# Gated delta rule in a decoder layer: key-head loops of VectorE and ScalarE written out, taps copied a step earlier, two weight splits one level later

**Profiler page.** One profiled execution on the slowest core, in us unless ns is written; L12 is line 12 of the kernel. 1 busy time (PEld: TensorE's weight loads), 2 busy tenths in 40 slices (PEclk: granted clock), 3 DMA queues, 4 the chain that ended last, 5 costly groups with the idle time before them and its releaser, 6 DMA issues. The chain is left out here.

```text
span 2338.8 us, 56010 instructions
## 1 busy us (share of the span) xinstructions
PE 2090.1 (89%) x19136; PEld 1512.8 (65%) x19160; DVE 1779.7 (76%) x4181; ACT 1602.4 (69%) x4506; POOL 703.2 (30%) x610
## 2 busy tenths in 40 slices
PE   5699899899899899999999899668998999747998
PEld 2477677777777777777777777556666666424544
DVE  7677777778778778778778778447888888755997
ACT  3588788788788788778778778446776677633443
POOL 7212112112111121121121121104666666641332
PEclk8799999999999999999999999679999999977999
DMA  3100100000000000000000000062333332113111
GB/s 75 50 10 22 33 9 27 28 9 27 28 9 27 28 9 27 28 18 23 23 18 23 23 18 23 19 192 78 98 100 103 94 96 79 55 56 98 57 56 52
DMA packets 122930, 108.16 MB, mean 46 GB/s; under 512 B 12080, under 2 KB 97072, under 8 KB 122800
## 3 DMA queue, kind: packets, MB, share of 16 engines
q1 hardware_dynamic: 122800, 106.87, 14.7%
HBM read 72.24 MB, written 34.60 MB: 46 GB/s over the span
## 5 line engine op out<-in xcount | busy, mean ns | idle before, releaser
L588 PE MATMUL proj<-xn_hi,w_lo 128*128 x768 | 366.8, 478 | 0.0
L589 PE MATMUL proj<-xn_lo,w_hi 128*128 x768 | 307.3, 400 | 0.0
L590 PE MATMUL proj<-xn_hi,w_hi 128*128 x768 | 306.1, 399 | 0.0
L973 DVE SCALAR_TENSOR_TENSOR qkv<-conv_in,taps,qkv 128x512 f32<-128x512 f32 x384 | 279.6, 748 | 0.0
L1194 POOL TENSOR_TENSOR o_scale<-o_var,neg_half 128x4 f32<-128x4 f32 x68 | 67.6, 1010 | 572.4 <-DVE o_var L994 572.3
L1210 POOL TENSOR_TENSOR k_len<-sumsq,pos_half 128x4 f32<-128x4 f32 x32 | 47.1, 1472 | 599.1 <-DVE sumsq L1141 599.1
L1085 DVE TENSOR_TENSOR i_less_r<-bank_c,join_mask 128x256 f16<-128x256 f32 x330 | 124.4, 417 | 102.7 <-PE bank_c L652 102.1
L892 ACT ACTIVATE inv<-bank_b 128x256 f16<-128x256 f32 x330 | 112.2, 382 | 118.8 <-PE bank_b L673 114.9
L590 PEld LDWEIGHTS proj<-xn_hi,w_hi 128*128 128x128 f32 x768 | 146.3, 191 | 35.1
L588 PEld LDWEIGHTS proj<-xn_hi,w_lo 128*128 128x128 f32 x768 | 145.9, 190 | 24.3
L839 ACT ACTIVATE g_mask<-mask_ge,g_cols 128x128 fp32r<-128x128 f32 x528 | 158.0, 408 | 0.0
(11 more groups left out here) (287 smaller groups left out, 5909.9 us busy)
## 6 DMA issues: line engine op xcount, KB each, us to landing
out_t<-o_out SPq DMA_DIRECT2D x68, 256.0 KB, 2.0
o_raw<-out_t SPq DMA_DIRECT2D x32, 512.0 KB, 5.5
w_raw<-in_L_attn_W_qkv_dram SPq DMA_DIRECT2D x36, 256.0 KB, 2.8
wq_dram<-wq_q SPq DMA_DIRECT2D x48, 128.0 KB, 2.0
w_raw<-in_L_attn_W_z_dram SPq DMA_DIRECT2D x18, 256.0 KB, 2.7
x_sb<-in_x_dram SPq DMA_DIRECT2D x16, 256.0 KB, 2.7
x_in<-in_x_dram SPq DMA_DIRECT2D x16, 256.0 KB, 5.7
wq_raw<-in_L_ffn_w_gate_dram SPq DMA_DIRECT2D x16, 256.0 KB, 2.7
```

Source lines behind the costliest of these rows:

```text
L588: pe.matmul(out, w_lo[:, k, cols], sh.xn_hi[:, k, tok], start=(k == 0), stop=False)
L589: pe.matmul(out, w_hi[:, k, cols], sh.xn_lo[:, k, tok], start=False, stop=False)
L590: product = pe.matmul(out, w_hi[:, k, cols], sh.xn_hi[:, k, tok], start=False, stop=(k == KT - 1))
L973: dve.scalar_tensor_tensor(out=out, in0=conv_in[:, j, :, k:k + T], scalar=taps[:, j, k:k + 1], in1=out, op0=ALU.mult, op1=ALU.add).then_in ...
```

**Timings so far.**

- time, median of 3 runs: 2345.78 us (2344.98 to 2346.96)
- time of the profiled execution: 2340.47 us
- span of its profile: 2338.8 us
- TensorE busy: 2090.1 us (89%)
- VectorE busy: 1779.7 us (76%)
- ScalarE busy: 1602.4 us (69%)
- GpSimd busy: 703.2 us (30%)
- first and last copy of taps in the span: 76.4 us and 1295.1 us

**Reference program.**

```python
mixed = hidden_states @ W_qkv
mixed = _causal_conv_silu(mixed.transpose(0, 2, 1), conv_w).transpose(0, 2, 1)   # 4 taps per channel
q, k, v = jnp.split(mixed, [KEY_DIM, 2 * KEY_DIM], axis=-1)
...
def step(S, inp):
    qt, kt, vt, gt, bt = inp
    S = S * jnp.exp(gt)[..., None, None]
    v_adj = (vt - jnp.einsum('bhk,bhkv->bhv', kt, S)) * bt[..., None]
    S = S + kt[..., None] * v_adj[..., None, :]
    o = jnp.einsum('bhk,bhkv->bhv', qt, S)
    return (S, o)
...
o = o * lax.rsqrt(var + EPS) * norm_weight
o = o * jax.nn.silu(z)
return o.reshape(Bb, Tt, VALUE_DIM) @ W_out
```

**Modification.**

- The loop over key heads is written out eight times on VectorE and on ScalarE. The loop of two steps within a head stays. TensorE and GpSimd keep their loops.
- A head's taps are copied in the last step of the head before, ahead of that step's last two subtractions (head 0's ahead of all steps). The drain goes; a new semaphore, `taps_done`, tells ScalarE.
- VectorE makes the low parts of tiles 4 and 5 at levels 1 and 2 of the first step rather than at levels 0 and 1. ScalarE makes their high parts where it did.
- The last head no longer loads and splits weights for a head that isn't there. The stores of its steps stay.

```diff
@@ semaphores
-        conv = sem("conv")
+        conv, taps_done = sem("conv"), sem("taps_done")
@@ SyncE
                 with sp.Fori(0, HK - 1) as g:
                     key_head(g, 1)
-                key_head(HK - 1, 0)
+                with sp.Fori(0, PAIRS) as p:
+                    store(PAIRS * (HK - 1) + p)
@@ ScalarE
                     act.wait_ge(conv, CONVS * n + FIRST)
+                    if this_g is not None:
+                        act.wait_ge(taps_done, this_g + 1)
                     act.wait_ge(ss_ps, n + FIRST)
                     act.activation(th[:, :, :], qkv[:, 2:4, :], ACT.Tanh).then_inc(th_done, 1)
...
-                with act.Fori(0, HK) as g:
+                for g in range(HK):
                     step(PAIRS * g, True, g, None)
                     with act.Fori(1, PAIRS - 1) as p:
                         step(PAIRS * g + p, True, None, None)
-                    step(PAIRS * g + PAIRS - 1, True, None, g + 1)
+                    step(PAIRS * g + PAIRS - 1, True, None, g + 1 if g + 1 < HK else None)
@@ VectorE
+                def head_taps(g):
+
+                    dve.wait_ge(conv, CONVS * PAIRS * g + FIRST)
+                    by_kind = sh.conv_half[:, 0:2 * HK, :].rearrange("p (a h) j -> p a h j", a=2)
+                    dve.tensor_copy(taps[:, 0:2, :], by_kind[:, :, g, :])
+                    dve.tensor_copy(taps[:, 2:4, :], sh.conv_half[:, 2 * HK + 2 * g:2 * HK + 2 * g + 2, :]).then_inc(taps_done, 1)
...
-                        if this_g is not None and l in (0, 1):
-                            split(4 + l, TILES * this_g + 5 + l)
+                        if this_g is not None and l in (1, 2):
+                            split(3 + l, TILES * this_g + 4 + l)
...
                     if project:
                         off_gate(n + 1)
+                    if next_g is not None:
+                        head_taps(next_g)
                     for s in S:
                         dve.wait_ge(o_ps[s], 2 * n + 2)
...
-                with dve.Fori(0, HK) as g:
-                    dve.wait_ge(conv, CONVS * PAIRS * g + FIRST)
-                    by_kind = sh.conv_half[:, 0:2 * HK, :].rearrange("p (a h) j -> p a h j", a=2)
-                    dve.tensor_copy(taps[:, 0:2, :], by_kind[:, :, bass.ds(g, 1), :].rearrange("p a h j -> p a (h j)"))
-                    dve.tensor_copy(taps[:, 2:4, :], sh.conv_half[:, bass.ds(2 * HK + 2 * g, 2), :])
-                    dve.drain()
+                head_taps(0)
+                for g in range(HK):
                     step(PAIRS * g, True, g, None)
                     with dve.Fori(1, PAIRS - 1) as p:
                         step(PAIRS * g + p, True, None, None)
-                    step(PAIRS * g + PAIRS - 1, True, None, g + 1)
+                    step(PAIRS * g + PAIRS - 1, True, None, g + 1 if g + 1 < HK else None)
```

**Predicted.** TensorE was taken to set the pace within a head. Waits of 18.5 and 20.6 us (39.1) plus some 15 of clock, less 5, left about 48 us saved: 2298 us, range 2284 to 2322.

**After the run.** New time over old: 0.9782, so faster.

The changed kernel takes 2295.41 us (median of four runs, 2293.33 to 2297.64) against 2346.37 us before: 51 us less, a ratio of 0.9782 with a 95% interval of 0.9765 to 0.9799. The predicted 2298 us lay 2.6 us above it.

The account below looks back on a forecast made before the run.

Parts of the forecast that it names:

- TensorE sets the pace within a head: Steps within a head: TensorE is the bound, busy 40.83 us of a middle step's 41.20 us.
- The wait at the turn of VectorE's loop: Turn between heads: TensorE's 2.64 us wait for the first inverse goes, 7 turns, 18.5 us.
- The wait for tile 4: Level 0 of first steps: TensorE's 2.58 us behind VectorE's wait for ScalarE's high part goes, 8 times, 20.6 us.
- The 5 us that the prediction kept back: First and last steps: tap copies, the splits' remaining work and imperfect filling may keep 5 us of the gain.
- The clock: TensorE's matmuls behind the two waits: lower clock estimated to cost 1 us each, some 15 us more gained.
- The sum: Whole kernel: 39.1 us of waits and some 15 of clock, less 5, leave about 48 us gained.
- The tap copies: Last step of a head: two copies of 0.17 us each, in the last products' shadow, counted within the 5 us.
- The rival: Inner loops' entries and exits: VectorE stalls 16 x 2.44 = 39 us, over 50 with clock, about 2360 us; slower 0.03.

**Why the prediction was right.**

**The main cause.** Two standstills of VectorE held up TensorE, one at each of the seven turns of VectorE's loop over heads and one in the first step of each head. The first is gone, and of the second 0.7 us a head is left. The first was the jump of VectorE's loop back over a whole head: with that loop alone put back, 18.7 us of 51 came back for six turns, and VectorE stood 2.6 us at each turn with nothing to wait for. The other was the low part of a head's fifth weight tile (tile 4), which VectorE came to in level 0 before ScalarE had made the high part: with that split and the next one level later and nothing else changed, the kernel took 2321.24 us, 26 us less than before. In the stage (31 of the 32 steps, 49.3 us shorter) the two runs give 21.04 us for six turns (by estimate 24.5 for the seven before) and 23.19 us, together 47.7 us.

**TensorE sets the pace within a head.** This held. A middle step takes 41.2 us before and 41.2 to 41.4 us after. What TensorE no longer waits for VectorE, 35.1 us in the two waits, came off its time outside matmuls, which fell by 34.85 us.

**The wait at the turn of VectorE's loop, put at 7 x 2.64 = 18.5 us.** TensorE's wait for the first inverse fell from 28.5 to 10.1 us in the stage, by 18.4. What is left was never the turn's: it is spread over 30 waits of 0.4 us at most.

**The wait for tile 4, put at 8 x 2.58 = 20.6 us.** This term was too large by 3.9 us. TensorE's wait in the levels fell from 21.9 to 5.2 us, by 16.7, and the prediction took the whole wait as gone. VectorE's wait for the high part, 2.61 us in head 3, is gone, but about 0.7 us of TensorE's is left a head, one level later: VectorE makes the low part for 0.92 us ahead of the next level's product, and TensorE stands for part of that. The 5 us that the prediction kept back for such remains covers it: 39.1 less 5 is 34.1, and TensorE's time outside matmuls fell by 34.85 us. The 5 us was not added up from single remains, so its coming this close is in part luck.

**The clock, put at about 15 us, 1 us behind each wait.** The same 14,020 matmuls took 14.49 us less, about three tenths of what the stage gained. By place it was 1.2 us a turn (7.39 us back with VectorE's loop put back, six turns) and 0.8 us a first step (6.39 us less with the later splits alone, eight steps). The granted clock was 0.93 in a head's first step, which held both waits, and is 1.00 in it now. Two windows of 1.7 us show it closer, behind the first inverse of head 3, before and then after (length; busy time of TensorE's matmuls, weight loads, VectorE, ScalarE and GpSimd; granted clock; DMA share and GB/s):

```profile
607.20:608.90 1.70, 1.70 (x5) 1.22 (x4) 1.58 (x6) 0.55 (x2) 0.00 (x0) 0.50 0.00 0
```

```profile
587.00:588.70 1.70, 1.70 (x11) 1.38 (x10) 1.60 (x6) 0.61 (x3) 0.00 (x0) 1.00 0.00 0
```

Behind its wait of 2.64 us TensorE ran for these 1.7 us at 0.50, the lower of its two levels (1.2 GHz), where a projection's matmul took 0.63 us; without the wait it stays at 1.00 (2.4 GHz), and the same matmul takes about 0.40.

**The sum.** The terms, 39.1 and 15 less 5, add up to 49.1 us; the prediction put down 48. The slip is 1 us, far inside its range.

**The tap copies, moved ahead of the last subtractions of a step.** They cost nothing there, but they weren't worth moving either: with the copies and the drain back at the top of each written-out head the kernel took 2294.42 us, the same as the changed kernel.

**What the prediction didn't price.** ScalarE's loop: put back alone, it leaves the kernel at 2294.30 us. At the turn ahead of head 3 in the kernel before, ScalarE's branch back took 2.5 us to its loop's next instruction (596.4 to 598.9 us), VectorE's 2.8 us, but TensorE didn't come to wait for ScalarE's.

**The rival, that VectorE would stall at each entry into and exit from an inner loop of the written-out code.** It didn't happen. VectorE's "issue" waits, 17.6 us ahead of the taps and 2.2 us behind them before, are absent after the change. Its price didn't add up either: 39 us of stalls and 16 of clock on 2298 us make 2353 us, not about 2360.

**Why the jump is slow.** The sequencer's records show where the time goes. For the kernel before, VectorE's loop over heads at the turn ahead of head 3, and the loop of two within a head (operation, count, duration in ns, first and last start in us):

```profile
L1169 DVEq COMPARE_BRANCH  x1: 63/63/63, 599.6 to 599.6; - x1
L1169 DVEq FUSED_REGOPS  x1: 63/63/63, 602.4 to 602.4; - x1
```

```profile
L1176 DVEq FUSED_REGOPS  x2: 58/58/58, 649.1 to 690.6; - x2
L1176 DVEq COMPARE_BRANCH  x1: 63/63/63, 690.3 to 690.3; - x1
```

The branch itself takes 63 ns both times. Back over a whole head, the loop's first instruction follows 2.8 us after the branch; back over a single step, 0.3 us. Between the long branch and that instruction, in the window from 599.6 to 602.4 us, one instruction packet was moved; around the short turn, from 686 to 692 us, none:

```profile
q14 instruction: 1, 0.01, 0.8%
```

It lies 1.0 us behind the branch, and one lies there at each of the seven turns; with VectorE's loop alone put back, one lies 1.0 to 1.2 us behind the branch at each of the six. So the long jump goes with a fetch of code, though the profile doesn't say which engine a packet is for. The Trainium skill ("Runtime: NRT & Kernel Launch", section "Instruction fetch mechanics") says that prefetch is sequential and that a taken branch to a target outside the two pages at hand makes the engine wait for a fetch. This trace agrees, with 2.8 us for the long jump and 0.3 us for the short one. That the length of the jump decides was not tried by itself: no run changed the length of a loop's body alone.

**What to carry to other kernels.**

Look for idle time put down to "issue" ahead of the first instruction of a loop's body, and at who waits behind it: on VectorE the long jump cost TensorE 3.5 us a turn with its clock, on ScalarE nothing. Write out the loop of the engine whose turn the bounding engine waits on; the others can stay, as ScalarE's could here. Where an engine works in order, an operation that waits for another engine's product holds up all behind it (2.6 us a head here): place it after that product is made; here one level later took away all but 0.7 us a head.

**What was not expected of the hardware.**

Writing the loops out made less instruction traffic, not more. For the whole execution, before and then after:

```profile
q14 instruction: 102, 0.84, 0.1%
```

```profile
q14 instruction: 67, 0.55, 0.1%
```

With ScalarE's loop put back it is 81 packets, with VectorE's 83: 14 and 16 more for six turns each, 2.3 to 2.7 packets a turn. Eight copies of the code moved fewer packets than one copy that is jumped back over. On TensorE, the turn of the same nest of loops took 0.2 us from its outer branch (598.8 us) to the next register instruction (599.0 us), though its step is over 400 matmuls; why it is spared was not tried.
